# The loading order at the start of a kernel of two mixer, FFN, attention and expert blocks: mixer matrix first, the first context in four pieces, later contexts last

### What is the reference?

```python
x = x + _L0_xattn_ref(_layernorm(x), ctx_2048, decay, W_in, b_in, W_out, b_out, gamma, beta)
x = x + _L0_ffn_ref(_layernorm(x), ...)          # 512 -> 2 * 2048 -> 512, Hadamard transforms
x = x + _L1_xattn_ref(_layernorm(x), ctx_2048, mask)
x = x + _L1_ffn_ref(_layernorm(x), ...)          # 32 experts, 8 of them for each token

def _L0_xattn_ref(Z, kv, decay, W_in, b_in, W_out, b_out, gamma, beta):   # the mixer
    K = sigmoid(decay)
    x = einsum('btd,ed->bte', kv, W_in) + b_in
    states = scan(s = K * s + x_t)               # over the 1024 rows of a context
    summary = mean(einsum('btd,ed->bte', states, W_out) + b_out, axis=1, keepdims=True)
    y = Z + summary
    mu, var = mean(y), var(y)                    # over the last axis
    return (y - mu) / sqrt(var + 1e-5) * gamma + beta
```

### What was edited?

The first context comes in four loads of 512 KB, one for each chunk of features, behind `winT`, and each chunk is summed and multiplied as it lands; `woutT` comes behind them, and then x. The first later context no longer loads ahead of x, nor the second between the down rows; all four go behind the down rows and the first FFN weights, and the sums of the first one move from before the first normalisation to behind the last one (the other sums move up by two places, so that six instead of four stand in one row before the first FFN chunk). The states of the first batch are formed ahead of the wait for x. GpSimd adds beta to x in place of VectorE. Some semaphores are used twice.

```diff
@@ -366,9 +366,10 @@
         def _(sp):
 
             sp.dma_start(COLS[:, :], a_cols).then_inc(s_const, 16)
-            sp.dma_start(cxT, a_ctxT.rearrange("(k p) t -> p k t", p=P)).then_inc(s_cx0, 16)
             sp.dma_start(winT, a_winT.rearrange("(k p) e -> p k e", p=P)).then_inc(s_wio, 16)
-            sp.dma_start(woutT, a_woutT.rearrange("(k p) e -> p k e", p=P)).then_inc(s_wio, 16)
+            for k, landed in enumerate((s_cx0, s_rel[2], s_mask, s_gk)):
+                sp.dma_start(cxT[:, k, :], a_ctxT[k * P:(k + 1) * P, :]).then_inc(landed, 16)
+            sp.dma_start(woutT, a_woutT.rearrange("(k p) e -> p k e", p=P)).then_inc(s_spare, 16)
 
             def load_x(first, last):
                 sp.dma_start(X[:, first * D:last * D].rearrange("p (t d) -> p t d", d=D),
...
@@ -388,22 +389,20 @@
                 first, count = (0, 4, 8)[i], (4, 4, 8)[i]
                 sp.dma_start(wd2[i], d_down.rearrange("(c p) d -> p c d", p=P)[:, first:first + count, :]).then_inc(s_rel[i], 16)
 
-            load_context(0)
             load_x(0, TT)
             sp.dma_start(ROWS[:, :, :], a_rows).then_inc(s_rows, 16)
             sp.dma_start(ident[:, :], a_ident).then_inc(s_rows, 16)
             sp.dma_start(had[:, :, :], a_had).then_inc(s_rows, 16)
             sp.dma_start(hadf[:, :, :], a_hadf).then_inc(s_rows, 16)
             sp.dma_start(tri[:, :, :], a_tri).then_inc(s_rows, 16)
-            load_down(0)
-            load_context(1)
-            load_down(1)
+            for i in range(2):
+                load_down(i)
             sp.wait_ge(s_ttr, KC)
             for i in range(2, 4):
                 load_down(i)
-            load_context(2)
             load_weights(0)
-            load_context(3)
+            for h in range(4):
+                load_context(h)
 
             def load_piece(s):
                 sp.dma_start(CST[:, :], a_kv[bass.ds(s, 1), :, :].rearrange("a p w -> p (a w)")).then_inc(s_cpl, 16)
...
@@ -546,6 +545,11 @@
             for w in range(V):
                 pool.dma_start(first[:, 2 * w:2 * w + 2], a_x[0:1, 2 * w:2 * w + 2]).then_inc(s_add[w], 16)
 
+            pool.wait_ge(s_x, 16)
+            pool.wait_ge(s_rows, 80)
+            for t in range(TT):
+                pool.tensor_tensor(with_beta[t], xt(t), ROWS[:, 1, :], ALU.add).then_inc(s_rc0, 1)
+
             pool.sem_inc(s_eo, 1)
             pool.sem_inc(s_cst, 1)
             pool.sem_inc(s_ed, 1)
...
@@ -937,8 +941,8 @@
             dve.wait_ge(s_pre, 5)
             v.tensor_scalar(sm[:, 2:2 + KC], COLS[:, C_BIN:C_BIN + KC], sm[:, 1:2], 1.0 / T2, ALU.mult, ALU.mult)\
                 .then_inc(s_pre, 1)
-            dve.wait_ge(s_cx0, 16)
-            for k in range(KC):
+            for k, landed in enumerate((s_cx0, s_rel[2], s_mask, s_gk)):
+                dve.wait_ge(landed, 16)
                 wait(dve, s_ttr, k)
                 v.tensor_tensor_reduce(out=junk, in0=cxT[:, k, :], in1=vrow[:, ::-1], scale=1.0, scalar=0.0,
                                        op0=ALU.mult, op1=ALU.add, accum_out=cm[:, k, 0:1]).then_inc(s_ttr, 1)
...
@@ -1196,34 +1200,34 @@
                 dve.wait_ge(s_smp, b + 1)
                 v.tensor_tensor(SUMM[:, b, :], PS[:, 2 + b % 2, :], ROWS[:, 2, :], ALU.add).then_inc(s_summ, 1)
 
-            for n in range(2):
-                sum_context(n)
+            dve.wait_ge(s_pre, 6)
+            dve.wait_ge(s_st, 1)
+            for k in range(KC):
+                v.tensor_scalar(sT[:, k, 0:1], PS[:, 4 + k, 0:1], 1.0 / T2, sm[:, 2 + k:3 + k], ALU.mult, ALU.add).then_inc(s_sT, 1)
             dve.wait_ge(s_x, 16)
             mixer_ln(0, 0)
-            dve.wait_ge(s_pre, 6)
-            dve.wait_ge(s_st, 1)
-            states(0, 1, 1)
             inverse_root(0)
+            dve.sem_inc(s_z, TT)
             dve.wait_ge(s_rows, 80)
-            for t in range(TT):
-                v.tensor_tensor(with_beta[t], xt(t), ROWS[:, 1, :], ALU.add).then_inc(s_z, 1)
             spread(0)
             dve.wait_ge(s_summ, 1)
             mixer_ln(0, 1, True)
             for stage in range(2, 8):
+                if stage == 5:
+                    dve.wait_ge(s_rc0, 2 + TT)
                 mixer_ln(0, stage, beta=with_beta)
-            sum_context(2)
+            sum_context(0)
             for k in range(KC):
                 chunk_lo(0, k)
                 if k == 1:
-                    sum_context(3)
+                    sum_context(1)
             ffn_weights_lo(0)
-            sum_context(4)
+            sum_context(2)
             for j in range(KC):
                 if j < 3:
-                    sum_context(5 + j)
+                    sum_context(3 + j)
                 hadamard_lo(0, j)
-            for n in range(8, 12):
+            for n in range(6, 12):
                 sum_context(n)
             ffn_chunk(0, slice(0, 1), 0)
             for c in range(4):
...
@@ -1676,9 +1680,13 @@
             def down_chunk(c, bank):
                 mm(PS[:, bank, :], hadf[:, 1, :], wd2_chunk(c), start=True, stop=True).then_inc(s_w2p, 1)
 
-            pe.wait_ge(s_wio, 32)
-            pe.wait_ge(s_ttr, KC)
-            states(0, 1, 1)
+            pe.wait_ge(s_wio, 16)
+            for k in range(KC):
+                pe.wait_ge(s_ttr, k + 1)
+                for ec in range(KC):
+                    last = mm(PS[:, 4 + ec, 0:1], winT[:, k, ec * P:(ec + 1) * P], cm[:, k, 0:1], start=(k == 0), stop=(k == KC - 1))
+            last.then_inc(s_st, 1)
+            pe.wait_ge(s_spare, 16)
             pe.wait_ge(s_sT, KC)
             for k in range(KC):
                 last = mm(PS[:, 2, :], sT[:, k, 0:1].to_broadcast([P, P]), woutT[:, k, :], start=(k == 0), stop=(k == KC - 1))
```

More of the change, by code:

```diff
@@ L308, in build @@
         s_const, s_rows, s_wio, s_x, s_gk, s_mask = (sem(n) for n in (
-            "const_landed", "rows_landed", "mixer_weights_landed", "x_landed", "router_landed", "mask_landed"))
-        s_cx0, s_xr2 = sem("first_context_landed"), sem("later_x_landed")
+            "const_landed", "rows_landed", "mixer_in_landed", "x_landed", "context3_then_router_landed", "context2_then_mask_landed"))
+        s_cx0, s_xr2 = sem("context0_landed"), sem("later_x_landed")
         s_cx = [sem(f"mixer_context_landed{i}") for i in range(5)]
@@ L313, in build @@
         s_wd = [sem(f"down_rows_landed{i}") for i in range(2)]
-        s_rel = [sem(f"down_chunks_landed{i}") for i in range(3)]
+        s_rel = [sem(n) for n in ("down_chunks0_landed", "down_chunks1_landed", "context1_then_down_chunks2_landed")]
         s_wst = sem("down_rows_stored")
@@ L352, in build @@
         s_tpad = s_dec
-        s_pd, s_spare, s_pad, s_res = (sem(n) for n in ("pads_step", "spare_rows_stored", "expert_padded", "residual_stored"))
+        s_pd, s_spare, s_pad, s_res = (sem(n) for n in ("pads_step", "mixer_out_landed_then_spare_rows_stored", "expert_padded", "residual_stored"))
         s_tp, s_tq, s_tab = sem("table_product"), sem("table_step"), sem("rows_then_all_tables_ready")
@@ L800, in router_exp @@
                 act.activation(rexp, rlog, ACT.Exp, bias=RS[:, 0:1]).then_inc(s_rex, 1)
-            act.wait_ge(s_gk, 16)
+            act.wait_ge(s_gk, 32)
             act.activation(gkh[:, :, :], gk, ACT.Copy, scale=E_S).then_inc(s_gkh, 1)
@@ L878, in _ @@
             due = [act.snap(x, donate=True, min_val=16, max_val=16 * NE) for x in due]
-            act.wait_ge(s_spare, 16)
+            act.wait_ge(s_spare, 32)
             def load_early(t):
@@ L1429, in place @@
                 v.tensor_scalar(POS[:, t % ZN, :], M8[:, 1, :], -1.0, None, ALU.add).then_inc(s_pos, 1)
-            dve.wait_ge(s_rc0, 3)
+            dve.wait_ge(s_rc0, 3 + TT)
             dve.wait_ge(s_gkh, 1)
             v.scalar_tensor_tensor(gkl[:, :, :], gk, E_S, gkh[:, :, :], ALU.mult, ALU.subtract).then_inc(s_gkl, 1)
-            dve.wait_ge(s_mask, 16)
+            dve.wait_ge(s_mask, 32)
             v.tensor_scalar(bias, mask, 1.0, 1e30, ALU.subtract, ALU.mult).then_inc(s_bias, 1)
@@ L1808, in _ @@
                 if f == 3:
-                    pe.wait_ge(s_rel[2], 16)
+                    pe.wait_ge(s_rel[2], 32)
                 for c in folds_after(f):
```

### What does the profiler show before the change?

One profiled execution on the slowest core, in us unless ns is written; L12 is line 12 of the kernel. 1 busy time (PEld: TensorE's weight loads), 2 busy tenths in 40 slices (PEclk: granted clock), 3 DMA queues, 4 the chain that ended last, 5 costly groups with the idle time before them and its releaser, 6 DMA issues.

```text
span 1460.2 us, 27798 instructions
## 1 busy us (share of the span) xinstructions
PE 1373.6 (94%) x7685; PEld 745.9 (51%) x7686; DVE 965.2 (66%) x2434; ACT 577.9 (40%) x1075; POOL 383.6 (26%) x313
## 2 busy tenths in 40 slices
PE   4799999999999999999999749999999999999996
PEld 3344444444444444454444326666666666666663
DVE  7979856975896545677776636555655565556654
ACT  0454443444344444432222114444444444444442
POOL 1000000000000000005556553353343443444443
PEclk9899999999999999999999859999999999999998
DMA  9975777767676778837667778999999999989886
GB/s 371 397 274 195 257 262 230 253 208 238 216 243 220 237 259 301 270 132 273 232 238 274 293 264 210 250 213 267 266 260 241 247 241 237 261 220 224 161 162 86
DMA packets 132697, 353.44 MB, mean 242 GB/s; under 512 B 15008, under 2 KB 15520, under 8 KB 125728
## 3 DMA queue, kind: packets, MB, share of 16 engines
q1 hardware_dynamic: 73488, 215.11, 43.6%
q0 software_dynamic: 34640, 85.74, 25.6%
q10 hardware_dynamic: 24512, 51.89, 10.9%
HBM read 196.87 MB, written 155.81 MB: 242 GB/s over the span
## 4 chain that ended last, share of the span: by engine, by line
PE 67%; DVE 18%; DMA 3%; ACT 3%; issue 3%; another core or an unknown queue 1%; SPq 1%; ACTq 1%; POOL 0%; POOLq 0%; DVEq 0%
PE PS L1720 18%; PE PS L1722 18%; PE PS L1721 18%; PE PS L1983 4%; PE PS L2017 2%; PE PS L2016 2%; PE PS L2006 2%; DMA split_experts<-HT 1%; DVE EX L1338 1%; ACT EX L775 1%; DVE HT L1162 1%; DVE EX L1344 1%; DVE st L1049 1%; DVE nw L1078 1%
## 5 line engine op out<-in xcount | busy, mean ns | idle before, releaser
L607 POOL DMA_INDIRECT out<-BIG,EX x159 | 247.7, 1558 | 339.8 <-issue 198.5
L1720 PE MATMUL PS<-BIG 128*128 (+1 forms) x795 | 269.2, 339 | 10.9 <-DVE BIG L1613 9.1
L1721 PE MATMUL PS<-BIG 128*128 (+1 forms) x795 | 269.2, 339 | 0.0
L1722 PE MATMUL PS<-BIG 128*128 (+1 forms) x795 | 269.2, 339 | 0.0
L1720 PE MATMUL PS<-HT,BIG 128*128 128x512 f16 (+1 forms) x512 | 194.1, 379 | 4.4 <-DVE EX L1153 1.5
L1721 PE MATMUL PS<-HT,BIG 128*128 128x512 f16 (+1 forms) x512 | 194.0, 379 | 0.0
L1722 PE MATMUL PS<-HT,BIG 128*128 128x512 f16 (+1 forms) x512 | 194.0, 379 | 0.0
L579 POOL DMA_INDIRECT rows_by_expert<-HT,POS x128 | 124.4, 972 | 121.4 <-DVE POS L1429 86.4
L1618 DVE SCALAR_TENSOR_TENSOR BIG<-PS,BIG 128x192 f32<-128x192 f32 x159 | 56.6, 356 | 139.0 <-ACT BIG L840 110.0
L1721 PE MATMUL PS<-BIG,EX 128*128 128x512 f16 (+1 forms) x376 | 143.5, 382 | 0.6 <-issue 0.6
L1720 PE MATMUL PS<-BIG,EX 128*128 128x512 f16 (+1 forms) x376 | 143.5, 382 | 0.2 <-DVE EX L1157 0.2
(11 more groups left out here) (262 smaller groups left out, 2193.7 us busy)
## 6 DMA issues: line engine op xcount, KB each, us to landing
BIG<-rows_by_expert ACTq DMA_DIRECT2D x159, 280.0 KB
HT<-in_experts SPq DMA_DIRECT2D x64, 640.0 KB, 4.9
split_experts<-HT SPq DMA_DIRECT2D x128, 320.0 KB, 2.8
BIG<-split_experts SPq DMA_DIRECT2D x32, 1280.0 KB
CST<-in_kv SPq DMA_DIRECT2D x64, 256.0 KB, 4.9
split_context<-RT SPq DMA_DIRECT2D x64, 256.0 KB, 4.8
BIG<-split_context SPq DMA_DIRECT2D x7, 2048.0 KB
rows_by_expert<-X SPq DMA_DIRECT2D x32, 280.0 KB
```

Source lines behind the costliest of these rows:

```text
L607: pool.indirect_dma_start(a_out, bass.IndirectOffsetOnAxis(ap=IDY[:, u % V:u % V + 1], axis=0), yt[u % V], None, compute_op=ALU.add).then_ ...
L1720: mm(out, lh, rh, start=first, stop=False)
L1721: mm(out, lh, rl, start=False, stop=False)
L1722: return mm(out, ll, rh, start=False, stop=last_group)
```

### What were the times without the change?

| | us |
|---|---|
| median of 3 runs | 1463.85 |
| lowest to highest | 1462.45 to 1464.95 |
| the profiled execution, its own time | 1462.02 |
| its span | 1460.2 |
| TensorE busy | 1373.6 (94%) |
| VectorE busy | 965.2 (66%) |
| ScalarE busy | 577.9 (40%) |
| GpSimd busy | 383.6 (26%) |

### What did the forecast say?

It took a dependent chain in the first 70 us, gating TensorE's long run, as the bound. Bias addition 6.7 us sooner, with 0.5 us allowed back for two sums, gave 1457.6 us, range 1455.5 to 1461.0.

### Did it help?

New time over old: 0.9976, so close to no change.

| | before | after |
|---|---|---|
| median, us | 1464.18 | 1461.51 |
| runs | 22 | 22 |
| ratio | | 0.9976 (95% interval 0.9968 to 0.9984) |

The ratio is worth 3.5 us of 1464 (2.3 to 4.7). In a second session the same pair gave 0.9987 (0.9976 to 0.9997), so the gain is there, and of some 2 to 4 us. The first 70 us are the same in both to 0.25 us.

What follows compares the result with a forecast made beforehand.

Steps and rivals of the forecast that it cites:

- The mechanism: First 70 us: one dependent chain sets when TensorE begins its long run of products; a lead gained there should last.
- a start near 22.5: Output bias addition, after summary products (near 21.8) and inverse root (near 22.4): starts near 22.5 us, 6.7 us sooner.
- The step that failed: Before the output bias addition: the beta additions move to GpSimd, said to be idle there; no cost was given.
- the products behind the last piece: First context: last piece lands near 12.0 us; its sum, a quarter of the products, states and summary end near 21.8.
- its own terms: Summary path: last context piece near 12.0 us, sum 1.23, quarter of products 1.75, states on VectorE 0.6, summary products 5.84.
- x landed: Loading of x: with the first later context's megabyte loading later, x lands near 17.2 us instead of 19.88.
- down-row products stayed ahead of the transposes: TensorE idled 4.49 us before the transposes at 51.04; down rows land two megabytes sooner, so they stay ahead.
- The two sums: Before the first silu: two sums, some 2.7 us of VectorE, nearly all hidden behind TensorE's down chunks; 0.5 us allowed.
- the strongest way to the other side: Loading saturated until about 88 us: earlier work merely waits for chunks, experts and contexts, and the two sums show; 1464.5 us.

### Why was the forecast right in sign and too large?

**The mechanism held, at half the size.** The forecast put the gain in one chain of the first 70 us and expected it to last because TensorE is busy almost without a break behind it. It said 1457.6 us, a gain of 6.2; the measured gain was 3.5 (ratio 0.9976, interval 0.9968 to 0.9984), and 1.9 when the pair was measured again (0.9987). The least gain in its range was 2.9. The second measurement lies below that, so the range was met with some luck.

The main cause of the gain is that the first context's pieces are multiplied as they land: the state products start at 9.38 us instead of 14.71, and the addition of the output bias, which begins the second half of the mixer, at 25.82 instead of 29.25. The first up/gate product of the FFN follows at 64.80 instead of 67.75, and the attention at 616.39 and 618.45 in two traces instead of 620.16 and 621.67. With the products in one go again, all loads left as changed, the bias addition was back at 29.37 and the first product at 68.40: the earlier x alone gains nothing that shows. The whole times do not separate these two kernels (0.9992, interval 0.9981 to 1.0003, against 0.9987 in the same session), so the cause rests on the early rows and on the size of the lead, 2.95 us for a gain of 3.5. The pieces alone, with x as late as before, were not run; in the kernel before the inverse root of x ended at 25.69, so a start near 22.5 needed the earlier x too.

**The step that failed: the beta additions move to GpSimd, "which is idle there".** The forecast gave them no price. GpSimd was idle, and its additions were still not free. They ran from 21.88 to 26.80 us, across the inverse root (the small dependent VectorE steps that form 1 / sqrt(var + eps) of x), and held three of its steps at 1.14 to 1.19 us each instead of 0.16: 3.0 us (3.51 less 0.48), on the chain. Each held step ended within 0.1 us of the end of one of GpSimd's additions. With the additions on VectorE all steps of the root took 0.16; with them later on GpSimd, the root of the first normalisation was free and two steps of the second were held; with them left out, the bias addition came at 23.16 and the first product at 61.63. The forecast said 22.5 for the bias addition, 6.7 us of lead; it was 3.4, and 6.1 without the additions. So the hold is 2.7 of the 3.3 us of lead that were missing at this place.

The Trainium skill, SBUF — State Buffer, section "Who interferes with whom", says that VectorE and GpSimd share a pair of ports under an exclusive lock: a VectorE instruction with two SBUF inputs contends with a GpSimd instruction that reads SBUF. It says the same of VectorE in a two-port mode, which tensor_scalar can enter under conditions on its operands: whichever issues first keeps the pair for its whole instruction, and the other blocks fully. The traces agree: two-input steps were held at 1.11 to 1.19 us and tensor_scalar steps at 0.94 and 1.19, with no hold on the statistics, which read one input (2.47 us for four, beside GpSimd or not), or on the bias addition, which reads one of its inputs from PSUM (0.69 beside GpSimd's fourth addition). Whether the tensor_scalar steps ran in such a mode no run here shows.

**A smaller miss: the products behind the last piece.** The forecast let a quarter of the state products (1.75 us) follow the last sum, and had the summary products end near 21.8; its own terms (12.0, 1.23, 1.75, 0.6 and 5.84) add up to 21.4. But one piece's products take 1.74 us and a new sum comes every 1.4, so they queue: they ran without a break from 9.38 to 16.34, and the summary products ended at 22.9. In the changed kernel this is hidden behind the held root; when the additions are left out, it sets the bias addition at 23.16.

**What held.** x landed at 17.3 (forecast 17.2). TensorE's down-row products stayed ahead of the transposes, with 5.13 us idle there. The two sums moved in front of the first silu made it wait 3.88 us instead of 1.12, and TensorE lost 0.1 of its lead over it, where 0.5 had been allowed. The loss that the forecast named as the strongest way to the other side, saturated loading that eats the lead, did not come: the lead was 2.95 us at the first product and 2.81 at the later states' products.

**What stays open.** Whether a larger lead would reach the end in full. Without the beta additions the lead was 5.75 us at the attention's start, but the time only 4.4 us shorter (2.2 to 6.7). With the additions on VectorE the first product came 4.1 us sooner than before, but the ratio was 0.9993 (0.9982 to 1.0005). Its one trace lost 1.6 us around products of three columns, where TensorE's granted clock stood at half (1.2 GHz) for 6.9 us; the seven other traces have 3.4 to 3.5 there, the one with the largest lead too, so this belongs to that execution and not to the lead. Single traces scatter as much as the effect: two of the unchanged kernel differ by 1.3 us at the first product and by a pause of some 4 us near 835 us, and two of the changed kernel by 2.1 us at the attention's start.

### What carries over to other kernels?

An idle GpSimd is no free place for additions while VectorE runs a chain of tiny dependent steps: here each GpSimd addition of 128x512 let about one step by, so a 0.16 us step was paid at nearly the 1.23 us of the addition. Put such work beside statistics or operations that read PSUM, which were not held here, or leave it on VectorE: the four additions cost 2.6 us there, the hold 3.0. When a load is cut into pieces, compare the consumer's time for one piece with the spacing of the pieces before counting only the last one.

### What did the runs show of the hardware that was not expected?

- VectorE's steps on 4 numbers of each partition lost about 1.0 us each beside GpSimd's additions of 1.23 us, and GpSimd lost nothing that shows: four additions took 4.9 us across held steps and beside statistics alike. A 128x512 VectorE operation with two inputs took 0.805 us instead of 0.74 when it began 0.25 us before the end of GpSimd's last addition; what one loses in the middle of an addition no run shows.
- Single executions of one unchanged kernel have different early rows: the summary products took 5.83 us in one trace of before and 6.41 in the other, x landed 0.45 us later, and the bias addition moved by 1.0 us. A forecast drawn from one trace carries that much.
- After TensorE's transposes near 835 us, ScalarE went on 4.0 to 4.1 us after their end, in traces of both kernels and in all but one, with no releaser that the profile names; in that one it went on after 0.03 us.
